# Constant transposes and a new order of the weight preparation in the fill of a two-layer graph kernel

## The diff under test

After the first transposes of `z1` (step -2) TensorE runs 40 more transposes of a constant tile into an unused bank. ScalarE and VectorE make hT's halves of that first graph ahead of Wab's halves. The scaling of W2 and W1's high half move on ScalarE from the middle to the end of step -1, W1's low half on GpSimd to the end of step -1. TensorE's sums for W2 move behind uT in step 0, VectorE's centring behind uT's low half in step 0, and W2's low half on GpSimd from ahead of step 0 to behind `rstd3` in step 0.

```diff
@@ -12,6 +12,7 @@
 EPS_LN = 1e-5
 EPS_DEG = 1e-6
 WARM_UP = 24
+KEEP_UP = 40
 TINY = 1.1754944e-38
 
 
@@ -260,8 +261,6 @@
                     pool.wait_ge(adj_hi_ready, ahead.count(1))
                     pool.tensor_tensor(adj_lo[:, :, :], adjT_s[ahead.slot][:, :, :], adj_hi[:, :, :].bitcast(F32),
                                        ALU.subtract).then_inc(adj_lo_ready, 1)
-                if first.exists and not b.exists:
-                    w1_low()
                 if far.exists:
 
                     pool.wait_ge(mv1_ready, far.count(1))
@@ -275,6 +274,8 @@
                     pool.tensor_tensor(ve3[:, :], var3[:, :], eps_ln[:, :], ALU.add).then_inc(ve3_ready, 1)
                     pool.wait_ge(ve3_ready, b.count(1))
                     pool.tensor_tensor(rstd3[:, :], ve3[:, :], neg_half[:, :], ALU.pow).then_inc(rstd3_ready, 1)
+                if b.exists and not done.exists:
+                    w2_low()
                 if ahead.exists:
 
                     pool.wait_ge(B_hi_ready, ahead.count(1))
@@ -293,8 +294,10 @@
                     pool.wait_ge(h2_ready, first.count(1))
                     pool.tensor_tensor(y[first.slot][:, :, :], y[first.slot][:, :, :], h2[:, :, :],
                                        ALU.add).then_inc(ypart_ready, 1)
-
-            run(pool, step, {-3: constants, 0: w2_low})
+                if first.exists and not b.exists:
+                    w1_low()
+
+            run(pool, step, {-3: constants})
 
         @block.scalar
         def _(act):
@@ -348,6 +351,8 @@
                 if ahead.exists:
                     act.wait_ge(T_ready, ahead.count(1))
                     act.activation(hT_hi[:, :, :], ps_T, ACT.Relu).then_inc(hT_hi_ready, 1)
+                    if not first.exists:
+                        wab()
                 if done.exists:
                     for c in range(NC):
                         act.wait_ge(qf_ready, done.count(NC, c + 1))
@@ -373,8 +378,6 @@
                     copy_gT(0)
                 if first.exists:
                     copy_A(1)
-                    if not b.exists:
-                        w1_hi_and_w2_scale()
                 if b.exists:
                     copy_gT(1)
                     act.wait_ge(g_ready, b.count(NC))
@@ -410,8 +413,10 @@
                     for c in range(NC):
                         i = act.activation(B_hi[:, c, 0:N], HT[:, c, :].bitcast(F32), ACT.Copy, scale=Be[:, c:c + 1])
                     i.then_inc(B_hi_ready, 1)
-
-            run(act, step, {-2: wab})
+                if first.exists and not b.exists:
+                    w1_hi_and_w2_scale()
+
+            run(act, step)
 
         @block.vector
         def _(dve):
@@ -461,6 +466,8 @@
 
                 if b.exists:
                     low_half(uT_hi_ready, b.count(1), uT_lo[:, :, :], ps_uT, uT_hi[:, :, :], uT_lo_ready)
+                    if not done.exists:
+                        w2_centre()
                 if first.exists:
 
                     for c in range(NC):
@@ -581,7 +590,7 @@
                                               rstd1[:, c:c + 1], ALU.add, ALU.mult)
                     i.then_inc(z1_ready, 1)
 
-            run(dve, step, {-2: wab, 0: w2_centre})
+            run(dve, step)
 
         @block.tensor
         def _(pe):
@@ -609,6 +618,10 @@
                 pe.wait_ge(const_ready, 1)
 
                 for _ in range(WARM_UP):
+                    pe.transpose(bank[6][:, 0:P], ones[:, :], ident[:, :])
+
+            def stay_warm():
+                for _ in range(KEEP_UP):
                     pe.transpose(bank[6][:, 0:P], ones[:, :], ident[:, :])
 
             def step(b):
@@ -630,6 +643,8 @@
                             lambda k: h2_hi[:, k, part(f)], lambda k: h2_lo[:, k, part(f)],
                             lambda k: A_hi[b.slot][:, k, :], lambda k: A_lo[b.slot][:, k, :]))
                     i.then_inc(uT_ready, 1)
+                    if not done.exists:
+                        w2_sums()
                 if first.exists:
 
                     pe.wait_ge(V_lo_ready, first.count(NC))
@@ -645,6 +660,8 @@
                         for c in range(NC):
                             i = pe.transpose(ps_T[:, f, part(c)], z1[:, c, part(f)], ident[:, :])
                     i.then_inc(T_ready, 1)
+                    if not first.exists:
+                        stay_warm()
                 if first.exists:
                     pe.wait_ge(B_lo_ready, first.count(1))
                     pe.wait_ge(w_lo_ready, first.count(1))
@@ -706,7 +723,7 @@
                                 (gT_hi[:, c, o, :], W2_hi[:, o, :]), (gT_hi[:, c, o, :], W2_lo[:, o, :]),
                                 (gT_lo[:, c, o, :], W2_hi[:, o, :]))]).then_inc(q_ready, 1)
 
-            run(pe, step, {-3: start, 0: w2_sums})
+            run(pe, step, {-3: start})
 
 
 def kernel(x, adj, L0_gnn_W, L1_gnn_W1, L1_gnn_b1, L1_gnn_gamma, L1_gnn_beta, L1_gnn_W2, L1_gnn_b2):
```

## What the kernel has to compute

```python
h = relu(layernorm(x))
deg = sum(adj, -1)
agg = (adj @ h) / max(deg, 1e-6)
x1 = x + relu(concat([h, agg], 2) @ W.T)              # W: 256 x 512
h2 = relu(layernorm(x1))
# second layer: two hypergraph convolutions
H = (adj != 0);  w = adj[:, 0, :]
Dn = 1 / (H @ w);  Be = 1 / H.sum(axis=1)             # 0 where not > 0
conv(v, W, b) = Dn * (H @ (Be * (H.T @ (v @ W.T)))) + b
g = layernorm(relu(conv(h2, W1, b1))) * gamma + beta  # W1: 512 x 256
y = conv(g, W2, b2) + h2                              # W2: 256 x 512
out = x1 + y
```

## The kernel as it stood

| | |
|---|---|
| time, median of 3 runs | 514.68 us (511.07 to 514.92) |
| span of the profiled execution | 513.5 us |
| TensorE matmul busy | 493.6 us (96%) |
| VectorE busy | 420.3 us (82%) |
| ScalarE busy | 369.1 us (72%) |
| GpSimd busy | 280.2 us (55%) |
| chain that ended last, TensorE's share | 91% |

### One profiled run, no edit

How to read it: one execution, slowest core, us unless ns; L and a number is a source line. 1 busy time by engine, 2 the same in 40 slices (tenths; PEclk the granted TensorE clock), 3 DMA queues, 4 the chain that set the end, 5 groups by cost and what they waited for, 6 DMA issues and landing times.

```text
span 513.5 us, 11307 instructions
## 1 busy us (share of the span) xinstructions
PE 493.6 (96%) x3368; PEld 455.6 (89%) x3368; DVE 420.3 (82%) x1382; ACT 369.1 (72%) x972; POOL 280.2 (55%) x496
## 2 busy tenths in 40 slices
PE   5879999999999999999999999999999999999975
PEld 5668999999999999999999999999999999999974
DVE  4588898888889888888988888898888888988753
ACT  2758777777877777787777778777777787777653
POOL 2366555656655565665556566555656655565541
PEclk8899999999999999999999999999999999999998
DMA  8101121110111111011111101111110111110001
GB/s 243 44 1 43 62 63 58 44 60 22 61 61 61 61 41 61 21 61 61 61 61 41 61 21 61 61 61 61 41 61 21 61 61 61 61 41 22 21 22 41
DMA packets 27915, 27.40 MB, mean 53 GB/s; under 512 B 1920, under 2 KB 27264, under 8 KB 27904
## 3 DMA queue, kind: packets, MB, share of 16 engines
q1 hardware_dynamic: 27904, 27.27, 16.3%
HBM read 18.88 MB, written 8.39 MB: 53 GB/s over the span
## 4 chain that ended last, share of the span: by engine, by line
PE 91%; ACT 3%; DVE 3%; DMA 1%; issue 1%; POOL 1%; SPq 0%; POOLq 0%; DVEq 0%
PE bank L591 83%; PE bank L683 5%; PE bank L646 3%; DMA WabT_raw<-WabT 1%; DVE z L580 1%; ACT gT_hi L336 0%; ACT W2g L311 0%; ACT squares L401 0%; DVE W2c L426 0%; DVE uT_lo L435 0%; DVE Wab_lo L420 0%; ACT uT_hi L340 0%; DVE h_lo L435 0%; ACT beta_bc L312 0%; ACT Wab_hi L303 0%
## 5 line engine op out<-in xcount | busy, mean ns | idle before, releaser
L361 ACT ACTIVATE g<-g 128x512 f32<-128x512 f32 x64 | 40.6, 634 | 68.7 <-DVE g L446 68.7
L591 PE MATMUL bank<-W_hi,gT_hi 128*128 128x256 f32 x256 | 72.8, 284 | 2.3 <-DVE A_lo L453 1.4
L591 PE MATMUL bank<-W_hi,gT_lo 128*128 128x256 f32 x256 | 72.5, 283 | 0.0
L591 PE MATMUL bank<-W_lo,gT_hi 128*128 128x256 f32 x256 | 72.4, 283 | 0.0
L253 POOL TENSOR_TENSOR ve<-mv,eps_ln 128x2 f32<-128x2 f32 x32 | 6.2, 195 | 105.3 <-DVE mv L510 105.3
L446 DVE SCALAR_TENSOR_TENSOR g<-bank,Dn,b_bc 128x512 f32<-128x512 f32 x64 | 48.0, 751 | 17.7 <-PE bank L591 17.0
L591 PE MATMUL bank<-Wab_hi,hT_hi 128*128 128x512 f32 x128 | 53.6, 419 | 3.8 <-DVE hT_lo L459 3.8
L591 PE MATMUL bank<-W_hi,uT_hi 128*128 128x512 f32 x128 | 50.6, 395 | 2.5 <-DVE uT_lo L435 2.5
L591 PEld LDWEIGHTS bank<-W_hi,gT_hi 128*128 128x128 f32 x256 | 48.3, 189 | 4.1 <-DVE A_lo L453 1.6
L435 DVE TENSOR_TENSOR uT_lo<-bank,uT_hi 128x512 fp32r<-128x512 f32 x32 | 22.1, 691 | 36.2 <-ACT uT_hi L340 36.2
L248 POOL TENSOR_TENSOR q_lo<-q,q_hi 128x256 fp32r<-128x256 f32 x64 | 45.9, 739 | 10.0 <-ACT q_hi L354 10.0
(11 more groups left out here) (112 smaller groups left out, 1795.5 us busy)
## 6 DMA issues: line engine op xcount, KB each, us to landing
x_s<-x SPq DMA_DIRECT2D x32, 256.0 KB, 2.7
adjT_s<-adjT SPq DMA_DIRECT2D x32, 256.0 KB, 3.0
out<-y SPq DMA_DIRECT2D x32, 256.0 KB, 2.2
WabT_raw<-WabT SPq DMA_DIRECT2D x1, 512.0 KB, 6.0
W1T_raw<-W1T SPq DMA_DIRECT2D x1, 512.0 KB, 7.3
W2T_raw<-W2T SPq DMA_DIRECT2D x1, 512.0 KB, 8.2
b_bc<-b SPq DMA_DIRECT2D x1, 256.0 KB, 5.6
b_bc<-b SPq DMA_DIRECT2D x2, 128.0 KB, 6.2
```

The source lines that it names most:

```text
L361: act.activation(g[:, c, :], g[:, c, :], ACT.Relu, accum_out=gsum[:, c:c + 1]).then_inc(g_ready, 1)
L591: i = pe.matmul(out_[:, 0:rhs.shape[-1]], lhsT, rhs, start=n == 0, stop=n == len(pairs) - 1)
```

## A guess before measuring

From 40.4 us on TensorE was taken to bound the kernel, with next to no idle time in the loop. 514.7 + 0.7 (step 0 late) + 6.4 (stall) + 2.7 (half clock) = 524.5 us, range 520 to 528.

## Timing with the edit

Change in run time: +2.0%.

The changed kernel takes 524.51 us (median of 4, 523.23 to 525.37), the kernel before 514.8 us (511.07 to 514.97). The ratio is 1.0199, 95% interval 1.0175 to 1.0224: slower by 2%, as forecast. The profiled execution spans 521.4 us, against 513.5 before.

A forecast was written before the change was run, and what follows sets the result against it.

The forecast's parts named there:

- The stall: Step 0, TensorE before the q product: waits for W2's low half, ready at 49.7 instead of q's start at 43.3; 6.4 us.
- The clock behind the stall: q product in step 0: half clock follows TensorE's wait, as after an earlier 3.2 us wait; costs another 2.7 us.
- What the work moved back costs: Step 0: W2's scaling, sums and centring queue before the first W1 product, eat the fill's gain, leave step 0 0.7 us late.
- The gain in the first QV: Fill, step -2: 40 transposes (4.7 us) keep full clock; QV takes 2.9 instead of 5.5 us, starts 1.2 late; net gain 1.4.
- A second loss of clock ahead of uT: Before uT in step 0: another drop of the clock would add some 1.5 us; not in the sum.
- The sum: Whole kernel: 514.7 + 0.7 + 6.4 + 2.7 = 524.5 us; 0.87 chance of slower by over 1%.
- The rival that the forecast took most seriously: First loop steps: slack absorbs the stall, clock stays full, only the 1.4 us gain remains, 513.3 us; within 1%: chance 0.09.

## Afterwards

### Why the prediction was right, and which of its steps were off

The main cause is the place of one GpSimd instruction. The change puts W2's low half, 2.3 us of work, behind rstd3 in step 0. Rstd3 needs the variance of g, which ScalarE finishes (45.95 us) only after the QV product (hT with Wab, ended at 43.1), and ahead of it in GpSimd's order stands the rstd of another graph's first norm, which ends at 46.15. So W2's low half starts at 47.11. TensorE needs it for the q product (gT with W2) right after QV and has nothing else to do in its fixed order. In the kernel before, q started at 43.30 us; in the changed kernel at 49.49 us, after a wait of 6.2 us on this operation. From there on TensorE is the bound, at the same pace in both kernels, so the delay is kept: 8.56 us behind at the first loop step, 8.57 us behind 420 us later. With the move of this instruction alone (beside a kernel before of 514.05 us) the kernel took 521.34 us (ratio 1.0136, 1.0077 to 1.0194); with all of the change but this move it took 517.4 us (1.0065, 1.0038 to 1.0092); with all of it 524.51 us (1.0199, 1.0175 to 1.0224). Of what is left without the move, the trace shows 0.8 us between the product with W1 and QV, where VectorE's operation x was held up beside GpSimd, and 1.5 us in a QV at the low clock.

Point by point:

- **The stall.** Forecast from the end of rstd3 plus the duration of the operation, against the start of q in the kernel before: 6.4 us. Measured: a wait of 6.2 us, and 6.4 us more between QV's start and q's start than before. Right, though the forecast named only the variance of g as what rstd3 waits for, and the other graph's rstd ahead of it in GpSimd's order ended 0.2 us later still.
- **The clock behind the stall.** Forecast: half clock in the q product costs 2.7 us. Measured: q took 5.24 us at a granted clock of mostly 0.50 instead of 2.87 us, 2.4 us more. Of two kernels with the change that differ in nothing but 54 constant transposes filling the stall, the one with them was 2.15 us faster (521.42 against 523.57), while the time from QV's end to q's start was 6.4 us in both. Right, slightly too large: the forecast took over the 5.5 us of slow work from another product, and here the low clock began 1.7 us before q did and ended with q. The Trainium skill (TensorE: Matmul & The Clock Gate, Part 1: The HAM clock gate) knows two states of the clock, half rate and full; the trace agrees, with a granted 0.50 and 1.00 and q's matmuls 0.21 us and 0.12 us apart.
- **What the work moved back costs.** The forecast let it eat the gain and leave step 0 0.7 us late. This step failed. QV in step 0 started at 40.25 us, 0.18 us earlier than before, not 0.7 later. The lead of the earlier stages was indeed eaten, by TensorE's sums for W2 (3.4 us, from 29.14), and the first product with W1 started at 35.07 instead of 34.86, 0.2 us late and not 0.7. Beyond that the forecast overlooked that VectorE's x, in step 0, no longer runs beside GpSimd's making of W2's low half: it took 0.68 us instead of 1.02 before, and 1.95 us when that was put back beside it with the other moves in place.
- **The gain in the first QV** (the hT with Wab product of step -2). Forecast: 1.4 us, start near 12 us. The forecast priced the 40 transposes at 4.7 us from a row of weight loads; they took 4.53 us. In the two profiles the product started at 11.8 us and ended 1.5 us earlier (14.78 against 16.25). But as a gain of the median time it isn't there: with the transposes and the hT order alone the kernel took 514.23 us, ratio 1.0005 (0.9983 to 1.0028). The loss of clock that they prevent isn't there in every execution. At a mean granted clock of 1.0 the kernel with them took 513.09 to 513.78 us in five executions, and the kernel before 511.61 and 511.63 us in two. The forecast read the gain from an execution of the kernel before with a mean of 0.988, one of its slow ones.
- **A second loss of clock ahead of uT** (in step 0, where TensorE waits 3.1 us for h2's low half), named as a risk of some 1.5 us and left out of the sum. It happened in one profiled execution and not in another with the same instructions up to there, and cost 2.0 us at q's start. Filling that wait cut the spread from 2.1 to 0.7 us, and two of the four executions of the changed kernel were some 1.6 us slower than the other two at a lower mean clock (0.987 against 0.993).
- **The sum.** Forecast 524.5 us, measured 524.51 us. That the two agree to 0.01 us is luck: the terms for stall, clock and step 0 add to 9.8 us, and the same terms in the two profiles to 8.56 us (7.9 us in the spans, since the last product of the kernel before ran 0.6 us slower). The medians lie 9.7 us apart because the two profiled executions are not typical. That of the changed kernel was its fastest, 523.23 us, 1.3 us below its median; that of the kernel before spans 513.5 us, and as the time is 1.8 us longer than the span in every execution on record, it took some 515.3 us, 0.5 us above its median. So the forecast's terms were 1.2 us too large and it did not foresee the 0.6 us at the last product, and the 1.8 us between the two profiled executions and the medians made up for both. That clock lost in some executions and not in others makes these 1.8 us is an inference from their mean granted clocks, as they have no traces.

The rival that the forecast took most seriously, slack in the first loop steps that would take up the stall, did not happen: not one tenth of a microsecond was recovered in the loop.

### What to carry to other kernels

Where engines run fixed orders, moving an operation back on an idle engine is not free: read what stands ahead of it in its new place, when that wait ends, and who needs the result first. A wait of the engine that bounds the kernel costs its length (here 6.2 us) and can cost a stretch at half clock behind it (here 2.2 to 2.4 us), and nothing gives that back later if the loop has no slack. A gain read from one profile at a lost clock is a gain of that execution; look at the spread of the times and at the mean clock of each execution before counting on it.

### What the runs showed of the hardware

- Float32 transposes of a constant tile held TensorE's granted clock at 1.00: 40 of them over 4.5 us and 54 over 6.1 us, 0.11 us apart, and the matmuls behind them ran at full speed at once. In the warm-up the spacing of 24 such transposes fell from 0.21 to 0.11 us near 6.6 us with nothing else run on TensorE, while the profile gave the granted clock as 1.00 throughout.
- The same code with the same 3.1 us wait kept the clock in one execution and lost it in another; a wait of 1.9 us, between two groups of four transposes, was followed by 0.50 in a third kernel; in a 6.2 us wait the clock stayed at 1.00 for over 4 us of it in one kernel (fell near 47.8 us, idle since 43.3) and for about 3 us in another (near 45.6 us, idle since 42.7).
- A VectorE operation with two SBUF inputs that started during GpSimd's 2.4 us subtraction ended 0.55 us after it, in the kernel before and in the one with W2's low half put back early, whether it had started 0.5 or 1.4 us before that end; alone it took 0.68 us.
